# Shorter rows for the expert units of an adaLN transformer block: one weight instead of 128 gates, and the gate applied at the end

## The edit

A row shrinks from 257 to 130 numbers: 128 inputs, one weight, one address. The weights are written into the rows by VectorE, and ScalarE's copies of the gates go. One load per unit brings whole rows; VectorE copies weight and address out of them into arrays with a place for each unit, so the separate load of gates goes. The scaling of a unit's result multiplies by the weight, broadcast along the row. The last pass has a multiply by `gb` for each group and works in place in `y_in`, without `out_sb`. VectorE's and GpSimd's loops over the units are unrolled.

```diff
-    ROW = 2 * D + 1
+    ROW = D + 2
...
             def load_x(u):
                 if u >= 2:
                     sp.wait_ge(xuT_mm, u - 1)
-                src = rows_dram[ds(row_of(u), BLK), 0:D].rearrange("(p t) d -> p t d", p=P)
-                sp.dma_start(xu[:, u % 2, :, :], src).then_inc(x_in[u % 2], 16)
-
-            def load_gates(u):
-                if u >= 2:
-                    sp.wait_ge(y_scaled, u - 1)
-                    sp.wait_ge(y_sent[u % 2], BT * 16 * (u // 2))
-                src = rows_dram[ds(row_of(u), BLK), D:ROW].rearrange("(p t) d -> p t d", p=P)
-                sp.dma_start(gu[:, u % 2, :, :], src).then_inc(g_in[u % 2], 16)
+                    sp.wait_ge(unit_taken, u - 1)
+                src = rows_dram[ds(row_of(u), BLK), :].rearrange("(p t) d -> p (t d)", p=P)
+                sp.dma_start(xu[:, u % 2, :, :].rearrange("p t d -> p (t d)"), src).then_inc(x_in[u % 2], 16)
...
-                for load, u in ((load_x, step + 4), (load_w1, step + 3), (load_w2, step + 2), (load_gates, step + 1)):
+                for load, u in ((load_x, step + 4), (load_w1, step + 3), (load_w2, step + 2)):
...
-            def send(u, q):
-                wait_apart(pool, y_scaled, u + 1)
+            def send(u):
+
+                q = u % 2
+                pool.wait_ge(y_scaled, u + 1)
                 for t in range(BT):
                     nc.gpsimd.indirect_dma_start(
-                        y_dram, bass.IndirectOffsetOnAxis(ap=gu[:, q, t, D:D + 1].bitcast(U32), axis=0),
+                        y_dram, bass.IndirectOffsetOnAxis(ap=unit_to[:, u, t:t + 1], axis=0),
...
-                act.wait_ge(wts_ready, g + 1)
-                for n in range(2):
-                    for t in range(GT):
-                        ins = nc.scalar.activation(row_buf[:, r, n, t, D:2 * D], gbB[:, b, :], ACT.Copy,
-                                                   scale=wts[:, k, n, t:t + 1])
-                ins.then_inc(gates_made, 1)
...
-                link(nc.vector.reciprocal(wts[:, k, 0, :], gap[:, k, 2, :]))
-                nc.vector.tensor_tensor(wts[:, k, 1, :], gap[:, k, 1, :], wts[:, k, 0, :], ALU.mult).then_inc(wts_ready, 1)
+                link(nc.vector.reciprocal(row_buf[:, r, 0, :, D], gap[:, k, 2, :]))
+                nc.vector.tensor_tensor(row_buf[:, r, 1, :, D], gap[:, k, 1, :], row_buf[:, r, 0, :, D],
+                                        ALU.mult).then_inc(wts_ready, 1)
...
             def x_lows(u, q):
 
                 dve.wait_ge(x_high, u + 1)
+                dve.wait_ge(x_in[q], 16 * (u // 2 + 1))
                 nc.vector.tensor_tensor(xuT[:, q, 1, :], bank(6), xuT[:, q, 0, :].bitcast(F32),
                                         ALU.subtract).then_inc(x_low, 1)
+                nc.vector.tensor_copy(unit_w[:, u, :], xu[:, q, :, D])
+                nc.vector.tensor_copy(unit_to[:, u, :], xu[:, q, :, D + 1].bitcast(U32)).then_inc(unit_taken, 1)
...
+                nc.vector.tensor_tensor(
+                    y_rows[:, q, :, :], bank(5).rearrange("p (t d) -> p t d", t=BT),
+                    unit_w[:, u, :].rearrange("p (t a) -> p t a", a=1).broadcast_to([P, BT, D]),
+                    ALU.mult).then_inc(y_scaled, 1)
...
-                nc.vector.tensor_tensor(out_sb[:, q, 0, :], y_in[:, g, 0, :], y_in[:, g, 1, :], ALU.add).then_inc(sum_chain, 1)
-                dve.wait_ge(sum_chain, g + 1)
-                if g >= 2:
-                    dve.wait_ge(out_stored[q], g // 2 * 16)
-                nc.vector.tensor_tensor(out_sb[:, q, 1, :], out_sb[:, q, 0, :],
-                                        x_sb[:, g, :, :].rearrange("p t d -> p (t d)"), ALU.add).then_inc(out_ready, 1)
+                nc.vector.tensor_tensor(y_in[:, g, 0, :], y_in[:, g, 0, :], y_in[:, g, 1, :], ALU.add).then_inc(summed, 1)
+
+            def gate_up(g):
+                dve.wait_ge(summed, g + 1)
+                nc.vector.tensor_tensor(
+                    y_in[:, g, 1, :].rearrange("p (t d) -> p t d", t=GT), y_in[:, g, 0, :].rearrange("p (t d) -> p t d", t=GT),
+                    gbB[:, g // KG:g // KG + 1, :].broadcast_to([P, GT, D]), ALU.mult).then_inc(gated, 1)
+
+            def residual_up(g):
+                dve.wait_ge(gated, g + 1)
+                nc.vector.tensor_tensor(y_in[:, g, 0, :], y_in[:, g, 1, :], x_sb[:, g, :, :].rearrange("p t d -> p (t d)"),
+                                        ALU.add).then_inc(out_ready, 1)
```

More of the change, by code:

```diff
@@ L144, in adaln_block @@
         gap = sb("gap", [P, KG, 3, GT])
-        wts = sb("wts", [P, KG, 2, GT])
         rank = sb("rank", [P, GT, E])
@@ L193, in adaln_block @@
                 w2u = su("w2u", [P, 2, W2ROW], F32R)
-                xu = su("xu", [P, 2, BT, D])
-                gu = su("gu", [P, 2, BT, D + 1])
+                xu = su("xu", [P, 2, BT, ROW])
+                unit_w = su("unit_w", [P, UNITS, BT])
+                unit_to = su("unit_to", [P, UNITS, BT], U32)
                 xuT = su("xuT", [P, 2, 2, BLK], F32R)
@@ L201, in adaln_block @@
             y_in = sf("y_in", [P, NG, 2, GT * D])
-            out_sb = sf("out_sb", [P, 2, 2, GT * D])
         psum = ctx.enter_context(nc.psum_tensor("psum", [P, 8 * 512], F32))
@@ L268, in adaln_block @@
             sem(n) for n in ("modB_mm", "modB_copied", "modB_ready", "rows_made", "x2T_ready", "h2_ready", "g_mm"))
-        h2_copied, logit_gap, gap_exp, wts_ready, gates_made, chosen_ready, tally_done, rank_mm, pos_ready = (
-            sem(n) for n in ("h2_copied", "logit_gap", "gap_exp", "wts_ready", "gates_made", "chosen_ready", "tally_done",
+        h2_copied, logit_gap, gap_exp, wts_ready, chosen_ready, tally_done, rank_mm, pos_ready = (
+            sem(n) for n in ("h2_copied", "logit_gap", "gap_exp", "wts_ready", "chosen_ready", "tally_done",
                              "rank_mm", "pos_ready"))
@@ L275, in adaln_block @@
         w12_loaded, w_split, w_stored = sem("w12_loaded"), sem("w_split"), sem("w_stored")
-        x_in, g_in, w1_in, w2_in, y_sent = ([sem(f"{n}{q}") for q in range(2)]
-                                            for n in ("x_in", "g_in", "w1_in", "w2_in", "y_sent"))
+        x_in, w1_in, w2_in, y_sent = ([sem(f"{n}{q}") for q in range(2)] for n in ("x_in", "w1_in", "w2_in", "y_sent"))
         xuT_mm, x_high, x_low, up_mm, gelu_done, low_done, down_mm, y_evac, back_mm, y_scaled = (
@@ L280, in adaln_block @@
                              "y_scaled"))
-        high_chain, sum_chain, out_ready = (sem(n) for n in ("high_chain", "sum_chain", "out_ready"))
-        out_stored = [sem(f"out_stored{q}") for q in range(2)]
+        unit_taken, high_chain, summed, gated, out_ready, out_stored = (
+            sem(n) for n in ("unit_taken", "high_chain", "summed", "gated", "out_ready", "out_stored"))
         y_loaded = [sem(f"y_loaded{g}") for g in range(NG)]
@@ L474, in _ @@
                 sp.wait_ge(out_ready, g + 1)
-                sp.dma_start(out_v[g].rearrange("p t d -> p (t d)"), out_sb[:, g % 2, 1, :]).then_inc(out_stored[g % 2], 16)
-            for q in range(2):
-                sp.wait_ge(out_stored[q], NG // 2 * 16)
+                sp.dma_start(out_v[g].rearrange("p t d -> p (t d)"), y_in[:, g, 0, :]).then_inc(out_stored, 16)
+            sp.wait_ge(out_stored, NG * 16)
         @block.gpsimd
@@ L568, in gate_rows @@
                     link(nc.gpsimd.memset(no_rows[:, :, :], 0.0))
-                    nc.gpsimd.memset(no_rows[:, :, 2 * D:ROW].bitcast(U32), NOWHERE).then_inc(no_rows_made, 1)
+                    nc.gpsimd.memset(no_rows[:, :, D + 1:ROW].bitcast(U32), NOWHERE).then_inc(no_rows_made, 1)
                     pool.wait_ge(modB_copied, 3)
@@ L666, in _ @@
                     pool.wait_ge(rows_sent[r], g // ROW_RING * 2 * GT * 16)
-                link(nc.gpsimd.tensor_copy(row_buf[:, r, :, :, 2 * D].bitcast(U32), dest[:, :, g * GT:(g + 1) * GT]))
+                link(nc.gpsimd.tensor_copy(row_buf[:, r, :, :, D + 1].bitcast(U32), dest[:, :, g * GT:(g + 1) * GT]))
                 pool.wait_ge(h2_copied, g + 1)
-                pool.wait_ge(gates_made, g + 1)
+                pool.wait_ge(wts_ready, g + 1)
                 pool.wait_ge(pos_ready, g + 1)
@@ L675, in _ @@
                             row_buf[:, r, n, t, :], None).then_inc(rows_sent[r], 16)
-            def send(u, q):
-                wait_apart(pool, y_scaled, u + 1)
+            def send(u):
+                q = u % 2
+                pool.wait_ge(y_scaled, u + 1)
                 for t in range(BT):
                     nc.gpsimd.indirect_dma_start(
-                        y_dram, bass.IndirectOffsetOnAxis(ap=gu[:, q, t, D:D + 1].bitcast(U32), axis=0),
+                        y_dram, bass.IndirectOffsetOnAxis(ap=unit_to[:, u, t:t + 1], axis=0),
                         y_rows[:, q, t, :], None, bounds_check=2 * N - 1, oob_is_err=False).then_inc(y_sent[q], 16)
[L684 to L687, removed]
+            for u in range(UNITS):
+                send(u)
```

(66 more changed lines are left out.)

## The computation

```python
h = _layernorm(x, axis=-1) * (1 + cb) + sb
gates = (jnp.einsum('bsd,de->bse', h, gate_w) + gate_b) / temperature
weights, indices = jax.lax.top_k(gates, 2)
weights = jax.nn.softmax(weights, axis=-1)
u = jax.nn.gelu(jnp.einsum('bsd,edf->bsef', h, W1) + b1, approximate=False)
all_out = jnp.einsum('bsef,efd->bsed', u, W2) + b2
expert_out = jnp.take_along_axis(all_out, indices[..., None], axis=2)
x = x + gb * jnp.sum(expert_out * weights[..., None], axis=2)
```

## Where the time went without the edit

| | |
|---|---|
| time, median of 3 runs | 1134.11 us (1132.3 to 1134.94) |
| the profiled execution: its time, its span | 1137.25 us, 1135.4 us |
| busy: TensorE, VectorE, ScalarE, GpSimd | 898.2, 848.6, 747.6, 333.4 us |
| granted TensorE clock, mean over the span | 0.89 |
| 800 to 890 us, scatter of the rows: TensorE, VectorE, ScalarE, GpSimd busy | 21.9, 44.0, 26.9, 63.8 us |
| 950 to 1050 us, units: the same four | 81.5, 57.5, 56.7, 49.6 us |
| 950 to 1050 us: DMA share, mean granted clock | 0.67 to 0.68, 0.97 |
| 1100 to 1136 us, last pass: VectorE busy | 11.2 us |

### Profiler output for the unedited kernel

One profiled execution on the slowest core, in us unless ns is written; L12 is line 12 of the kernel. 1 busy time (PEld: TensorE's weight loads), 2 busy tenths in 40 slices (PEclk: granted clock), 3 DMA queues, 4 the chain that ended last, 5 costly groups with the idle time before them and its releaser, 6 DMA issues.

```text
span 1135.4 us, 25192 instructions
## 1 busy us (share of the span) xinstructions
PE 898.2 (79%) x7543; PEld 377.6 (33%) x7543; DVE 848.6 (75%) x1266; ACT 747.6 (66%) x1457; POOL 333.4 (29%) x673
## 2 busy tenths in 40 slices
PE   4769989999997997997997999997232297887850
PEld 3422222222332222232232232223232176666640
DVE  6889989998996997997996999883663165565533
ACT  2726878887886886886886888885233265565530
POOL 4441431031030130121121112113577235544550
PEclk9868999999998998998998999998555599999885
DMA  3341242232232222123223214101122466667636
GB/s 103 118 133 55 77 169 76 79 112 77 79 111 72 77 99 91 58 79 109 74 68 123 75 56 138 72 39 57 52 102 104 125 198 219 200 210 220 200 98 222
DMA packets 78374, 125.66 MB, mean 111 GB/s; under 512 B 12868, under 2 KB 47487, under 8 KB 78272
## 3 DMA queue, kind: packets, MB, share of 16 engines
q1 hardware_dynamic: 72256, 111.60, 30.2%
q0 software_dynamic: 6016, 12.64, 3.1%
HBM read 60.17 MB, written 65.46 MB: 111 GB/s over the span
## 4 chain that ended last, share of the span: by engine, by line
PE 47%; issue 12%; DMA 11%; ACT 10%; DVE 9%; POOL 6%; SPq 5%; DVEq 1%; ACTq 0%; POOLq 0%
PE psum L1309 18%; PE psum L1340 18%; ACT probs L779 8%; POOL rows_dram L673 5%; DMA w1u<-w_dram 4%; DVE nmax L987 3%; PE psum L1492 3%; PE psum L1297 2%; DMA q_stack<-nmaxT 2%; DMA y_dram<-y_rows,gu 2%; SPq L345 2%; PE psum L1326 2%; DMA out<-out_sb 1%; POOL y_dram L680 1%; ACT hid_hl L834 1%
## 5 line engine op out<-in xcount | busy, mean ns | idle before, releaser
L987 DVE TENSOR_REDUCE nmax<-psum 128x1 f32<-128x1024 f32 x512 | 594.4, 1217 | 69.9 <-PE psum L1297 67.2
L779 ACT ACTIVATE probs<-psum 128x512 f32<-128x512 f32 x1024 | 556.1, 595 | 115.1 <-PE psum L1309 108.9
L1309 PE MATMUL psum<-q_stack,k_stack 51*128 51x512 bf16 x1024 | 333.0, 390 | 41.6 <-issue 24.4
L1297 PE MATMUL psum<-k_stack,q_stack 48*128 48x512 bf16 x1024 | 333.7, 396 | 13.8 <-DVE nmax L987 11.2
L1340 PE MATMUL psum<-probs,v_stage 128*32 128x256 f32 x4096 | 332.5, 397 | 0.7
L544 POOL CAST nmax_p<-nmax 128x8 bf16<-128x8 f32 x64 | 12.1, 189 | 482.3 <-DVE nmax L987 482.3
L1340 PEld LDWEIGHTS psum<-probs,v_stage 128*32 128x32 f32 x4096 | 81.6, 108 | 205.4 <-ACT probs L779 145.4
L1309 PEld LDWEIGHTS psum<-q_stack,k_stack 51*128 51x128 bf16 x1024 | 68.3, 93 | 243.7 <-ACT probs L779 172.7
L680 POOL DMA_INDIRECT y_dram<-y_rows,gu x92 | 95.7, 1040 | 123.0 <-DVE y_rows L1182 101.1
L1168 DVE TENSOR_TENSOR hid_hl<-hid,hid_hl 128x512 fp32r<-128x512 f32 x92 | 64.3, 699 | 79.8 <-ACT hid_hl L834 78.2
L1492 PE MATMUL psum<-xuT,w1u 128*128 128x512 f32 x276 | 81.3, 451 | 32.8 <-DMA w1u<-w_dram 28.5
(11 more groups left out here) (174 smaller groups left out, 743.1 us busy)
## 6 DMA issues: line engine op xcount, KB each, us to landing
rows_dram<-no_rows SPq DMA_DIRECT2D x65, 514.0 KB, 3.9
w1u<-w_dram SPq DMA_DIRECT2D x23, 514.0 KB, 4.5
w2u<-w_dram SPq DMA_DIRECT2D x23, 512.5 KB, 4.7
gu<-rows_dram SPq DMA_DIRECT2D x23, 258.0 KB
xu<-rows_dram SPq DMA_DIRECT2D x23, 256.0 KB, 3.5
w_dram<-w_parts SPq DMA_DIRECT2D x8, 514.0 KB, 4.5
w_dram<-w_parts SPq DMA_DIRECT2D x8, 512.5 KB, 6.1
w_raw<-in_L_ffn_W SPq DMA_DIRECT2D x16, 256.0 KB, 4.1
```

The source lines that it names most:

```text
L779: nc.scalar.activation(probs[:, kt % RING, half * 512:(half + 1) * 512], st_bank(s, j), ACT.Exp, scale=SCALE).then_inc(exp_done, 1)
L987: nc.vector.tensor_reduce(nmax[:, s, qt:qt + 1], bank(mx_bank((s - AHEAD) % SLOTS, qt), 2), AX.X, ALU.max, negate=True).then_inc(mx_free, 1)
L1297: ins = mm(bank(at + half), q_stack[rows_of(s, 0, ROWS), place(s), qt * P:(qt + 1) * P], k_stack[rows_of(s, 0, ROWS), place(s), half * 512 ...
L1309: mm(st_bank(s, j), k_stack[rows_of(s, 0, KROWS), place(s), kt * P:(kt + 1) * P], q_stack[rows_of(s, 0, KROWS), place(s), half * 512:(half ...
```

## A guess before measuring

It took SyncE's in-order load queue, waiting at the gate load, to bound the units, not TensorE; 20 - 1 + 2 + 1 + 2.5 = 24.5 us off 1134.1 gave 1109.6 us, between 1099 and 1121.

## Timing with the edit

Change in run time: -3.2%.

The changed kernel takes 1097.87 us (median of 4 runs, 1097.05 to 1098.35), the kernel before 1134.53 us (4 runs, 1132.3 to 1135.23). The ratio is 0.9679, with a 95% interval of 0.9663 to 0.9696: 36.7 us or 3.2% faster.

The account below looks back on a forecast made before the run.

Parts of the forecast that it names:

- the wait in SyncE's queue: Units: the gate load holds up first-layer weights; deleting it gains 20 us of a possible 26 us of TensorE's waits.
- the start of the units: First units after the scatter: 1 us lost, taken off the 20 us gain.
- The discount for the new wait: Units: row load waits for VectorE's copies, weights land just in time; 20 us taken of a possible 26 us.
- The rival mechanism: Units: waiting on VectorE's copies holds row load and weights as long as the gates did; about 1152 us; slower 0.04.
- The scatter: Before the units: eight ScalarE copies, 2.44 us, go ahead of GpSimd's 64 issues, which run without pause; about 2 us gained.
- The end: Last two units: the wait for their gates goes, GpSimd's sends then follow each other directly; 1 us gained.
- The last pass: Final sum: VectorE's 7.57 us output-buffer wait goes, eight gate multiplies of 0.69 us are added; 2.5 us gained.

## Review

### Why the prediction was right about the wait and too small as a whole

The prediction was 1109.6 us, between 1099 and 1121; the kernel takes 1097.87 us.

**The main cause, the wait in SyncE's queue: right.** The prediction said that the load of the gates, which waits until an earlier unit's result rows have landed, holds up the first-layer weights in the same queue, and that deleting it frees TensorE from its waits for them. That is what made the kernel faster. Giving the gates four buffers in the kernel before, with its loops unrolled as after the change, so that their load no longer waits although all of it is still done, took the time from 1135.0 to 1106.8 us and the units to 182.4 us, the same as after the change (182.3 us, from 209.2). Putting the bare wait into the changed kernel, with no load, cost 16.1 us. It brings back 16.0 of the 26.9 us in the traces. Of the other 10.9 us, 5.7 us are TensorE's idle time and 5.2 us its busy time. The gate load takes the queue another 1.3 us before the row load and the weights can leave (1007.92 to 1009.26 us in the trace before), which would lengthen the waits, and with the bare wait only one first layer beyond the first two ran at the lower clock where the kernel before had five; but that this load makes the difference was not tested.

**The step that failed in the units: only TensorE's waits were priced, not the clock behind them.** The prediction took 20 us of a possible 26 us of waiting, less 1 us for the start of the units and plus 1 us for their end: 20 us, where the units gave 26.9 us. TensorE's idle time in that stretch fell from 44.3 to 23.8 us, 20.5 us, which is what was forecast. The other 6.4 us are its busy time, 164.9 to 158.5 us, for which the sum had no term: behind waits for the weights, five first layers of the kernel before took 4.34 to 4.62 us, in one of them at a mean granted clock of 0.63, where 3.07 us at 1.00 are usual, and after the change none of these five is left.

**The discount for the new wait: the size by luck.** The 6 us were taken off because the row load now waits for VectorE's copies and the weights would leave 6.5 us after an up-projection. They do leave late, but they land about 0.9 us before they are wanted, so that wait costs nothing: over all units, TensorE's wait for the first-layer weights fell from 28.5 to 2.8 us, the full amount. What took some of it back was another wait, for VectorE's subtraction, 2.1 us before and 7.3 us after, as a unit's chain now goes through ScalarE's GELU and VectorE's subtractions. At the start nothing was lost: the second unit's first layer follows the first by 7.88 us before and 7.95 us after.

**The rival mechanism came true without its price.** The prediction feared that the queue would wait for VectorE's copies as long as for the gates. It does, 45.4 us in 100 us against 43.0 us. But this wait ends earlier in the unit's cycle, and TensorE does not see it.

**The step that was missing: the clears in attention.** The sum had no term ahead of 798 us. In the traces attention ends 9.1 us earlier. SyncE clears the whole row array there, 65 stores that shrank from 514 to 260 KB, and between them goes the small store of the softmax shifts on which TensorE's score matmuls wait: 6.1 us in all before, no such wait after. Of the 9.1 us, 7.5 us are idle time of TensorE and 1.6 us busy time (80.4 to 72.9 and 703.6 to 702.0 us). With the rows padded back to 257 numbers the changed kernel took 1103.2 us, 5.3 us more; with 514 KB added to each clear it took 1121.5 us, 18 to 24 us more, and its trace has the loss in attention, 14.5 us idle and 11.4 us busy. So the bytes of the clears are shown to cost attention time. How much of the 9.1 us is theirs is less sharp: 5 to 7 us by the padded rows (medians and ratios), and the end of attention differs by 2.6 us between runs with identical attention. How they do it is half open. The Trainium skill, "DMA: Bandwidth & Descriptors", section "Queues, rings and completion order", says that each DMA engine consumes the descriptors of an issuer's ring in order; by that rule a shift store issued behind a clear starts behind the clear's descriptors on each engine that both use. The runs agree in part: with the clears issued behind the shift store, and the units freed of their wait, the kernel was 3 to 7 us faster, but a wait of 3.5 us for the shift store remained, and in the kernel before the same order changed nothing (ratio 0.9993).

**The scatter: 2 us forecast, 1.3 us found, and by another way.** Removing ScalarE's eight copies of 2.44 us bared the next thing behind them, VectorE's row addresses, and counted from the first normalized row the first issue comes no sooner (22.9 us before, 23.0 us after). The gain lies in the step from the last scatter to the first unit, 11.6 us before and 10.1 us after (last issue to first matmul); it took 10.0 to 10.1 us in the three runs whose rows have 130 numbers and 10.5 to 11.6 us in the five with 257. GpSimd's 64 issues take 81.8 us before and 81.9 us after, as forecast, whatever the row's length.

**The end: right.** GpSimd's sends of the last units follow each other directly, and from the last down-projections but one to the loads of the result rows it takes 21.2 us instead of 22.5 us, 1.2 us gained where 1 us was forecast. The last pass gained 2.9 us (25.9 to 23.0 us) where 2.5 us were forecast, by the forecast means: no wait for an output buffer, and eight more operations. That it fits so well is part luck: the operations follow each other every 0.60 us, not 0.69 us, and gaps of 2.1 us for loads that were still arriving make up for it.

Forecast 20 - 1 + 2 + 1 + 2.5 = 24.5 us; in the traces 26.9 + 1.3 + 2.9 + 9.1 = 40.2 us. Attention's 9.1 us and the 6.4 us of matmuls at the lower clock, for neither of which the sum had a term, are nearly all of the 15.7 us that were missed.

### What to carry to other kernels

Where one queue issues all loads in program order, ask of each wait in it what stands behind it, and when it ends against when the load behind it is wanted; its length says little, since 45 us of waiting in 100 us cost TensorE nothing here where 43 us had gone with a loss of 27 us over the units. When TensorE waits, look also at the granted clock of the matmuls behind the wait: 6.4 of those 27 us were there. Two more buffers for the one load that waits gave three quarters of this change's gain with no change of layout (tried with unrolled loops). When a buffer's row length changes, go through every place that touches the buffer, the clearing of it in an earlier stage too, and cost each of them from its own stage.

### What the runs showed of the hardware that was not expected

The DMA engines' share is a poor sign of what transfers cost. In the units they went from 0.65 to 0.82 busy, at 211 and 246 GB/s, and the units took 182.3 and 182.4 us. In attention they were far from full: 0.20 busy between 100 and 555 us after the change, 0.33 with 514 KB more per clear, and yet attention ended 25.9 us later in the trace. One small store on the critical path shares the clears' queue, and 12.6 us of the 25.9 us are TensorE's waits for that store; how the clears delay it stays half open, as said above.

A wait of TensorE can cost more than its length. Without the second store behind the clears TensorE's matmuls up to the first normalized row took 702.0 us, with it 713.3 us, and the granted clock from 100 to 555 us was 0.98 and 0.95; in the units the matmuls took 6.4 us longer where TensorE waited for weights. That the waits lower the clock is read from these rows; no run changed the clock alone.

The Trainium skill, "Perfetto Trace Analysis", section "DMA Optimizations", says that small DMAs, under 2 KB, have significant overhead per transfer. The loads here are of 256 KB and more, cut into short pieces, so it bears on them only by likeness. The kernel with the gates loaded apart, most of whose packets between 900 and 1050 us were under 2 KB (23045 of 29493), moved 246 GB/s at a share of 0.82, which is 300 GB/s for a fully busy share; the changed kernel, with whole rows (2335 of 11365), moved 211 at 0.65, or 325 GB/s. The direction is that of the page; here it was worth nothing, as the units show.
